# Second phase, VectorE: the tails' reciprocals and norms behind the fifth set's maxima instead of ahead of them

## The chip, the cores and the metric

The kernel runs on one core of a Trainium2 chip. The metric is the time of one execution on the device in microseconds; where several runs of a kernel are given, the median counts. The five engines of the core (TensorE for matmuls and transposes, VectorE, ScalarE, GpSimd, SyncE for transfers) each work through a list of instructions of their own, in order, and wait for each other by semaphores.

## What is computed

32 images become 36 tokens each by a linear map of their patches; 128 text tokens are put behind them, so each batch has 164 tokens of 256 numbers. Then come a causal attention with one head and a second attention with 16 heads whose tokens fall into two classes, each with a residual. Cut to what matters here, the second attention:

```python
sim = (qg_n[None, None] * q_n).sum(-1).mean(-1)
sim = (sim - sim.min()) / (sim.max() - sim.min())
pos = sim > 0.9                                   # the class of a token
logits = jnp.einsum('bqhd,bkhd->bhqk', q * scale, k)
def masked_attn(tok_mask):
    key_mask = jnp.concatenate([jnp.ones((Bx, REG), bool), tok_mask], axis=1)
    l = jnp.where(key_mask[:, None, None, :], logits, -jnp.inf)
    a = jax.nn.softmax(l, axis=-1)
    return jnp.einsum('bhqk,bkhd->bqhd', a, v)
x_pos = masked_attn(pos)
x_neg = masked_attn(~pos)
reg_out = (x_pos[:, :REG] + x_neg[:, :REG]) * 0.5
tok_out = jnp.where(pos[:, :, None, None], x_pos[:, REG:], x_neg[:, REG:])
out = jnp.concatenate([reg_out, tok_out], axis=1).reshape(Bx, Nx, Cx)
return out @ W_proj + b_proj
```

## The kernel before

The first phase (`first_phase`) makes the tokens, the first attention and the rows of queries, keys and values for the second. The second phase (`second_phase`), which the change touches, is the second attention with its projection.

It is a software pipeline over the 32 batches, in steps. Every engine has a list of stages `(lag, total, emit)`; in step s, `run_steps` (line 81) goes through the list and emits each stage for batch s - lag. So the order of the list is the order of the engine's instructions in a step, written out by hand. Four steps are unrolled in a loop from step 8 to 32, the steps before and after are written out, up to step 35.

A batch has 16 heads, handled in eight sets of two. A set is worked on twice: in step n its logits are made in the banks `pA` for the row maxima (VectorE, `a_max`, line 1435), and two steps later again, with the maxima put in, in the banks `pB`, for the exponentials (ScalarE, `e_set`, line 1375). Banks are used in turn: TensorE may write set i + 2 only when the maxima and the exponentials of set i are done (`banks_free`, the semaphores `freed[i]`), and set 0 and 1 of a step wait for sets 6 and 7 of the one before.

TensorE's order in a step (lines 1324 to 1334): sets 0 and 1; in odd steps the projection of a second batch's first 128 rows (`project(2)`, line 1319); the head sums of the second half (`pv_group(1)`, line 1264); the transpose of the maxima (line 1272); sets 2 and 3; the transposes of the head sums (`c1_first`, line 1283, `c1_tail`, line 1290); sets 4 and 5; the head sums of the first half (`pv_group(0)`); the transposes of the normed rows (`c2`, lines 1297 and 1298), below called c2; sets 6 and 7; in even steps the projection of the tails (`project(0)`), in odd steps that of the first batch's rows (`project(1)`). c2 waits for `on_ready[1]`, which the tails' norm counts up.

After c2, ScalarE copies its result into `of` (`of_copy`, line 1369), between the exponentials of sets 5 and 6; then come the exponential of set 6, the copies of the head sums (`os_copy(0)`, lines 1363 and 1364) and the exponential of set 7. GpSimd adds a few columns of `of` (`registers`, line 1072), and `project(1)` waits for that.

VectorE's order in a step: the maxima of sets 0 and 1, residuals of the output (line 1474), the maxima of sets 2 and 3, then for the batch three steps back the reciprocals of the denominators (`denominators`, line 1447) and the norms (`norm`, line 1456), each first for the 128 rows (index 0) and then for the tails of 105 rows (index 1), then the maxima of sets 4 to 7 and the tails' residual (line 1471). The reciprocals wait for the transposes c1, which they read; a norm waits for its own reciprocal.

Of the kernel before, what the change touches and what calls it, by code (L numbers as in the profile page):

```python
# [13 lines left out]
B, D = 32, 256  # L14
# [37 lines left out]
def need(eng, sem, count):  # L52

    if not isinstance(count, int) or count > 0:
        eng.wait_ge(sem, count)
# [863 lines left out]
def second_phase(nc, block, first, keep, scratch, out):  # L919
# [3 lines left out]
    with ExitStack() as ctx:  # L923
# [71 lines left out]
        def pair_of(n, half, k):  # L995

            return half * 2 + k // 2
# [386 lines left out]
        def _(dve):  # L1384
# [57 lines left out]
            def denominators(i):  # L1442
                def emit(n, k, half):
                    r, heads = SHAPES[i]
                    dve.wait_ge(s["c1_done"], 2 * n + 1 + i)
                    t4 = pX[0:r, i, 0:32 * heads].rearrange("p (h e) -> p h e", e=32)
                    dve.reciprocal(rd[0:r, i, 0:heads].rearrange("p (h a) -> p h a", a=1), t4[:, :, 16:17]).then_inc(s["rd_ready"], 1)
                return emit

            def norm(i):  # L1450
                def emit(n, k, half):
                    r, heads = SHAPES[i]
                    dve.wait_ge(s["rd_ready"], 2 * n + 1 + i)
                    need(dve, s["c2_done"], n)
                    t4 = pX[0:r, i, 0:32 * heads].rearrange("p (h e) -> p h e", e=32)
                    dve.scalar_tensor_tensor(out=on[0:r, i, 0:DH * heads].rearrange("p (h d) -> p h d", h=heads), in0=t4[:, :, 0:16],
                                             scalar=con[0:r, C_HALF:C_HALF + 1] if i == 0 else halves[0:r, 1:2],
                                             in1=rd[0:r, i, 0:heads].rearrange("p (h a) -> p h a", a=1).broadcast_to([r, heads, DH]),
                                             op0=ALU.mult, op1=ALU.mult).then_inc(on_ready[i], 1)
                return emit  # L1460

            def residual(part):
                def emit(n, k, half):
                    if k % 2 == (1 if part == 0 else 0):
                        return
                    p, pp = pair_of(n, half, k), k // 2
                    dve.wait_ge(s["f_done"], 3 * p + part + 1)
                    dve.wait_ge(s["hb_ready"], 2 * p + 2)
                    need(dve, st_out[pp], 48 * half)
                    if part == 1:  # L1470
                        dve.tensor_tensor(ot[pp][0:PT, 2, :], pX[0:PT, 1, 0:D], hb[0:PT, 2, :], ALU.add).then_inc(out_ready[1], 1)
                    else:
                        j = part // 2
                        dve.tensor_tensor(ot[pp][:, j, :], pX[:, 0, j * D:(j + 1) * D], hb[:, j, :], ALU.add).then_inc(out_ready[part], 1)
                return emit

            between = {1: [(4, B, residual(0)), (4, B, residual(2))], 3: [(3, B, denominators(0)), (3, B, norm(0)), (3, B, denominators(1)), (3, B, norm(1))],
                       7: [(3, B, residual(1))]}
            run_steps(dve, [(2, 1, clear_b)] + [stage for i in range(NG) for stage in [(0, B, a_max(i))] + between.get(i, [])], 0, *LOOP, NSTEP, 4)

# [59 lines left out]
```

## Time and profile before

| what | us |
|---|---|
| median of 3 runs | 612.03 |
| lowest and highest | 609.67, 612.04 |
| the profiled execution | 612.12 |
| its span, from the first to the last instruction | 610.3 |
| its mean granted TensorE clock | 0.969 |

The profile is of one execution. Times in it count from the start of the span. A step with an even number is followed here from 400.75 to 408.20, one with an odd number from 408.20 to 417.24. The ends of matmuls in a profile are modelled, since they are pipelined; the chain of waits puts a matmul's start where the one before it ends, so it can stand a little behind the start in the order of time.

### The profile page before, as it was taken

What the parts mean: (1) busy time and instruction counts of PE and PEld (TensorE: products, weight loads), DVE (VectorE), ACT (ScalarE), POOL (GpSimd) and SP (SyncE); (2) the same over time, 40 slices, a digit from 0 to 9 for tenths busy, and PEclk for the clock granted to TensorE, in tenths of its full rate; (3) what the DMA queues carried; (4) which work ended last, traced back from release to release, by engine and by line L of the source; (5) the groups of instructions that cost most, each with busy time, mean ns of one, the idle gap of its engine ahead of it and who ended that gap; (6) DMA issues with size and microseconds to landing.
All of it is one profiled execution on the core that took longest, in us unless ns stands there. A gap on an engine that the chain in (4) does not pass through costs nothing.

```text
span 610.3 us, 23874 instructions
## 1 busy us (share of the span) xinstructions
PE 562.5 (92%) x8641; PEld 383.6 (63%) x8641; DVE 418.5 (69%) x1084; ACT 331.6 (54%) x859; POOL 139.5 (23%) x348
## 2 busy tenths in 40 slices
PE   4868899999999999997998999899999999999995
PEld 3655677777777777665775555556656655655653
DVE  0245778888887888875235587778877777888731
ACT  0015355555655555554234566666766766666672
POOL 4010111121112111330200323322223333323320
PEclk9968999999999999998999599999999999999998
DMA  7741144544545543359230223322223332323100
GB/s 232 206 149 48 45 79 94 108 99 89 106 101 104 95 106 67 85 121 166 28 41 2 55 79 96 93 70 83 82 87 93 89 90 81 86 85 89 58 24 23
DMA packets 67369, 53.93 MB, mean 88 GB/s; under 512 B 44568, under 2 KB 56728, under 8 KB 67320
## 3 DMA queue, kind: packets, MB, share of 16 engines
q1 hardware_dynamic: 67320, 53.27, 36.4%
q8 instruction: 31, 0.51, 0.3%
q14 instruction: 18, 0.15, 0.1%
HBM read 30.19 MB, written 18.19 MB: 79 GB/s over the span
## 4 chain that ended last, share of the span: by engine, by line
PE 74%; DVE 9%; issue 4%; ACT 4%; SPq 3%; DMA 3%; POOL 2%; DVEq 0%; POOLq 0%; ACTq 0%
PE pO L1264 12%; PE pP L502 12%; PE pB L1205 10%; PE pX L1319 8%; PE pX L1283 3%; PE pP L472 3%; PE pV L502 3%; PE pS L502 3%; PE pO L185 3%; PE pB L185 3%; PE pT L509 3%; PE pA L1205 2%; PE pX L1297 2%; DVE x L818 2%; PE pV L572 1%
## 5 line engine op out<-in xcount | busy, mean ns | idle before, releaser
L1435 DVE TENSOR_REDUCE mx<-pA 128x3 f32<-128x492 f32 x256 | 159.5, 665 | 73.1 <-PE pA L1205 66.9
L1375 ACT ACTIVATE em<-pB 128x507 f32<-128x507 f32 x256 | 141.8, 592 | 28.5 <-PE pB L1205 28.2
L1205 PE MATMUL pB<-early 51*64 51x169 f16 (+1 forms) x1536 | 94.0, 243 | 5.8 <-DMA early<-mr 1.4
L1205 PE MATMUL pA<-early 50*64 50x164 f16 (+1 forms) x1536 | 91.5, 242 | 0.0
L1205 PEld LDWEIGHTS pB<-early 51*64 51x64 f16 (+1 forms) x1536 | 56.0, 104 | 40.7 <-issue 27.6
L1264 PE MATMUL pO<-em,vm 128*32 128x169 f32 (+1 forms) x2048 | 81.3, 322 | 0.0
L502 PE MATMUL pP<-x2t,wqk 128*128 128x328 f16 x384 | 59.9, 306 | 4.2 <-DVE x2t L866 2.7
L1319 PE MATMUL pX<-wp,of 128*128 128x256 f32 (+2 forms) x256 | 55.8, 412 | 4.7 <-POOL of L1072 3.9
L1264 PEld LDWEIGHTS pO<-em,vm 128*32 128x32 f32 (+1 forms) x2048 | 39.2, 109 | 31.9 <-issue 23.6
L1205 PEld LDWEIGHTS pA<-early 50*64 50x64 f16 (+1 forms) x1536 | 52.7, 106 | 1.7 <-issue 1.7
L502 PEld LDWEIGHTS pP<-x2t,wqk 128*128 128x128 f16 x384 | 35.7, 98 | 25.4 <-issue 5.5
L424 POOL TENSOR_SCALAR ve<-mv 128x3 f32<-128x3 f32 x32 | 6.3, 196 | 187.0 <-DVE mv L813 186.7
L1319 PEld LDWEIGHTS pX<-wp,of 128*128 128x128 f32 (+2 forms) x256 | 30.7, 163 | 17.4 <-POOL of L1072 7.3
L1363 ACT ACTIVATE os<-pO 128x256 f32<-128x256 f32 x64 | 24.8, 387 | 30.9 <-PE pO L1264 30.9
L502 PE MATMUL pV<-wvs,x1t 128*128 128x256 f16 (+2 forms) x384 | 39.7, 274 | 0.0
L710 ACT ACTIVATE qsq<-pP 128x656 f32<-128x656 f32 x16 | 11.5, 717 | 50.3 <-PE pP L502 50.3
L472 PE MATMUL pP<-wt,early 128*128 128x256 f32 x108 | 30.7, 448 | 8.3 <-DMA early<-xt 5.1
L502 PEld LDWEIGHTS pV<-wvs,x1t 128*128 128x128 f16 (+2 forms) x384 | 31.0, 101 | 7.0 <-issue 3.4
L1072 POOL TENSOR_TENSOR of<-of 128x10 f32<-128x10 f32 x32 | 6.7, 210 | 124.0 <-ACT of L1369 124.0
L1369 ACT ACTIVATE of<-pX 128x361 f32<-128x361 f32 x32 | 15.1, 473 | 33.5 <-PE pX L1298 33.5
L818 DVE TENSOR_SCALAR x<-h,mv,rs 128x256 f32 (+1 forms) x64 | 24.0, 417 | 12.9 <-POOL rs L426 12.9
L509 PE MATMUL pT<-con,x 128*128 128x128 f32 (+1 forms) x192 | 26.5, 274 | 6.6 <-DVE x L818 6.6
(174 smaller groups left out, 1004.5 us busy)
## 6 DMA issues: line engine op xcount, KB each, us to landing
q_stack<-qhl SPq DMA_DIRECT2D x64, 84.5 KB, 3.3
k_stack<-khl SPq DMA_DIRECT2D x64, 82.0 KB, 4.8
early<-k_stack SPq DMA_DIRECT2D x64, 82.0 KB
early<-q_stack SPq DMA_DIRECT2D x56, 89.8 KB
vall<-x2t SPq DMA_DIRECT2D x15, 328.0 KB, 4.7
out<-ot SPq DMA_DIRECT2D x16, 256.0 KB
early<-xt SPq DMA_DIRECT2D x9, 384.0 KB, 4.7
h<-txt SPq DMA_DIRECT2D x16, 184.0 KB
```

The lines of the kernel that those rows point to most:

```text
L185: mm = pe.matmul(dst, x[:, i, c, b * T + t:b * T + t + w], wv2[:, j, c, :], start=(m == 0), stop=(m == len(terms) - 1), skip_group_check=True)
L472: mm = pe.matmul(pP[:, n % 2, 0:D], xi[n % 3][:, c, :], wt[:, c, :], start=(c == 0), stop=(c == KE - 1))
L502: mm = pe.matmul(dst, lhs(i, c), rhs(j, c), start=(m == 0), stop=(m == len(terms) - 1), skip_group_check=True)
L509: mm = pe.transpose(pT[:, c, j * P:j * P + w], x[0:w, j, c * P:(c + 1) * P], ident[0:w, 0:w])
L818: dve.tensor_scalar(x[0:w, j, :], rows(n, j), mv[0:w, j, 0:1], rs[0:w, j:j + 1], ALU.subtract, ALU.mult).then_inc(s[ready], 1)
L1205: mm = pe.matmul(bank[c][GAP * m:GAP * m + w, u * rw:(u + 1) * rw], left[k][at:at + rows, slot * lw + c0:slot * lw + c0 + w], right[k][at: ...
L1264: return pe.matmul(pO[32 * q:32 * q + 32, u, G * TQ:(G + 1) * TQ], vm[k][rows, tail * VP + 17 * h:tail * VP + 17 * h + 32], em[rows, 2 * g ...
L1283: mm = pe.transpose(pX[:, 0, a * P:(a + 1) * P], os_[:, a, :], ident)
L1319: mm = pe.matmul(dst, of[b][:, first + c * step:first + c * step + w], wp[:, c, :], start=(c == 0), stop=(c == KC - 1))
L1363: nc.scalar.activation(os_[:, 2 * G:2 * G + 2, :], pO[:, :, G * TQ:G * TQ + P], ACT.Copy)
L1375: nc.scalar.activation(em[:, i, :], pB[i % 2][:, 0:3 * TQ], ACT.Exp).then_inc(freed[i], 1)
L1435: dve.tensor_reduce(mx[k % 2][:, 3 * first:3 * first + 3], pA[first % 2][:, 0:3 * T].rearrange("p (u t) -> p u t", t=T), AX_X, ALU.max).th ...
```

## The change

In VectorE's list of stages the reciprocal and the norm of the tails move from behind the maxima of the fourth set to behind those of the fifth (index 4). The reciprocal and the norm of the 128 rows stay. Every wait and every count of a semaphore stays with its instruction, and the lag stays 3.

```diff
-            between = {1: [(4, B, residual(0)), (4, B, residual(2))], 3: [(3, B, denominators(0)), (3, B, norm(0)), (3, B, denominators(1)), (3, B, norm(1))],
+            between = {1: [(4, B, residual(0)), (4, B, residual(2))], 3: [(3, B, denominators(0)), (3, B, norm(0))], 4: [(3, B, denominators(1)), (3, B, norm(1))],
                        7: [(3, B, residual(1))]}
```

## Rows read from the trace of the kernel before

**Rows 1.** The page, part 1: busy us, share of the span, instructions.
```profile
PE 562.5 (92%) x8641; PEld 383.6 (63%) x8641; DVE 418.5 (69%) x1084; ACT 331.6 (54%) x859; POOL 139.5 (23%) x348
```
**Rows 2.** Stretches: from:to, length, each engine's busy us, granted clock, DMA.
```profile
350.40:590.00 239.60, 231.97 (x5114) 142.33 (x5102) 186.35 (x384) 162.89 (x407) 72.33 (x170) 1.00 0.28 81
...
333.30:350.30 17.00, 16.38 (x251) 9.62 (x254) 8.21 (x16) 8.06 (x20) 4.62 (x10) 0.50 0.18 45
...
406.52:408.37 1.85, 1.85 (x44) 1.03 (x40) 1.46 (x4) 1.85 (x5) 0.21 (x1) 1.00 0.05 6
```
**Rows 3.** Chain of waits, even step: start, us, what.
```profile
404.86 1.16 PE pO L1264 x32
406.02 0.37 PE pX L1297 x2
```
**Rows 4.** Chain of waits, odd step, from c2 to the projection.
```profile
414.69 0.37 PE pX L1297 x2
...
415.19 0.48 ACT of L1369
...
415.86 0.20 POOL of L1072
...
416.11 1.13 PE pX L1319 x4
```
**Rows 5.** Order of time, VectorE, even step; last row: one reduction alone.
```profile
404.90 0.20 DVE L1447 RECIPROCAL rd<-pX 105x8 f32<-105x8 f32 x1
405.13 0.35 DVE L1456 SCALAR_TENSOR_TENSOR on<-pX,halves,rd 105x128 f32<-105x128 f32 x1
405.40 1.24 DVE L1435 TENSOR_REDUCE mx<-pA 128x3 f32<-128x492 f32 x2
...
412.31 0.66 DVE L1435 TENSOR_REDUCE mx<-pA 128x3 f32<-128x492 f32 x1
```
**Rows 6.** Order of time, TensorE's matmuls (PE) and weight loads (PEld), even step.
```profile
405.95 0.44 PE L1297 MATMUL pX<-con,on 128*128 128x128 f32 x2
...
406.12 0.14 PEld L1298 LDWEIGHTS pX<-con,on 105*128 105x128 f32 x1
406.41 0.11 PEld L1205 LDWEIGHTS pB<-early 51*64 51x64 f16 x2 [0.15 <-issue]
...
406.75 0.13 PEld L1205 LDWEIGHTS pB<-early 51*64 51x64 f16 x2
...
408.48 0.14 PEld L1205 LDWEIGHTS pB<-early 51*64 51x64 f16 x2
```
**Rows 7.** Order of time: the tails' norm, then c2, of three passes.
```profile
343.43 0.35 DVE L1456 SCALAR_TENSOR_TENSOR on<-pX,halves,rd 105x128 f32<-105x128 f32 x1
...
354.41 0.35 DVE L1456 SCALAR_TENSOR_TENSOR on<-pX,halves,rd 105x128 f32<-105x128 f32 x1
...
355.22 0.44 PE L1297 MATMUL pX<-con,on 128*128 128x128 f32 x2
...
578.81 0.35 DVE L1456 SCALAR_TENSOR_TENSOR on<-pX,halves,rd 105x128 f32<-105x128 f32 x1
...
579.63 0.44 PE L1297 MATMUL pX<-con,on 128*128 128x128 f32 x2
```
**Rows 8.** Order of time in the drain: the last tails' norm and c2.
```profile
601.70 0.35 DVE L1456 SCALAR_TENSOR_TENSOR on<-pX,halves,rd 105x128 f32<-105x128 f32 x1
...
602.10 0.44 PE L1297 MATMUL pX<-con,on 128*128 128x128 f32 x2 [1.16 <-DVE on L1456]
```
**Rows 9.** Order of time, ScalarE, even step: the copy after c2, the eighth exponential.
```profile
406.52 0.47 ACT L1369 ACTIVATE of<-pX 128x361 f32<-128x361 f32 x1 [0.97 <-PE pX L1298]
...
407.74 0.63 ACT L1375 ACTIVATE em<-pB 128x507 f32<-128x507 f32 x1
```
**Rows 10.** Line 1297's instructions: duration least/median/most ns, first and last start.
```profile
L1297 PE MATMUL pX<-con,on x64: 272/327/472, 345.8 to 602.3; 128*128 128x128 f32 x64
```

## The prediction, made before the changed kernel was run

> **What bounds the kernel now.** I read the page's busy shares first: TensorE is busy for 92% of the span, VectorE for 69% [rows 1]. That is an average over two phases, so the second view is the table of stretches for the second phase: from 350.4 to 590 TensorE is busy for 231.97 of 239.60 us at a granted clock of 1.00, ahead of it lies a stretch at 0.50 [rows 2]. So in the 28 steps concerned TensorE's instruction order is nearly the whole time, and VectorE matters only where TensorE stands still for it. The third view, the chain of waits in order of time, shows which of TensorE's instructions come close to that. In an even step the transposes of the normed rows (c2, line 1297) follow the head sums (line 1264) directly, at 406.02 [rows 3]: there the last norm was early enough. In an odd step c2 starts a chain that leaves TensorE: c2, ScalarE's copy of `of`, GpSimd's add, then the projection at 416.11 [rows 4]. Whatever delays c2 in an odd step delays that projection by the same amount.
>
> The fourth view is the order of time on VectorE [rows 5] beside that of TensorE [rows 6]. The second reciprocal starts at 404.90, the tails' norm at 405.13 and ends at 405.48, the fifth set's maxima start at 405.40. c2's record starts at 405.95. The tails' norm therefore has a margin of 405.95 - 405.48 = 0.47 us. It is the same in the first and in the last of the 28 passes: 355.22 - 354.76 = 0.46 and 579.63 - 579.16 = 0.47 [rows 7].
>
> **The change part by part.** No instruction is added, removed or made longer, no DMA or GpSimd instruction moves; on VectorE three instructions change places. *Ahead*: the fifth set's maxima move from 405.40 to 404.90, where the tails' reciprocal stood. *Back*: the tails' reciprocal and norm start one reduction later. A reduction takes 0.66, but two in a row take 1.24, so the next instruction starts 1.24 - 0.66 = 0.58 after it; the tails' norm and the reduction behind it overlap by the same 0.08 (405.48 against 405.40) [rows 5]. The two that moved back keep their spacing of 0.23, and the sixth set's maxima start where they did, since the same four instructions stand ahead of them.
>
> The price of the reduction in its new place is 0.58 if neighbours overlap as they do now, 0.66 if not. I take 0.58: the overlap of 0.08 stands both behind a reduction and behind a norm.
>
> So the tails' norm ends 0.58 later, at 406.06 in the step shown: 0.11 past the place at which c2 starts now. What a TensorE instruction that stands waiting loses after VectorE's end, the drain shows for this very pair: the norm ends at 601.70 + 0.35 = 602.05, c2 starts at 602.10, 0.05 later [rows 8]. From below the release is bounded by nothing at all; from above by the gate of a logit set, where the sixth set's maxima end at 405.40 + 1.24 = 406.64 and the weight load that waited for it starts at 406.75, so 0.11 [rows 5, 6]. I take 0.05, the same pair of instructions.
>
> Delay of c2 per step: 0.58 + 0.05 - 0.47 = **0.16 us** (0.11 with no release cost, 0.22 with that of the logit sets, 0.30 if the reduction also took its full 0.66).
>
> *What is queued behind c2 on TensorE*: the seventh and eighth sets, then a projection. Does the delay survive them? Odd steps: yes, by the chain above, which has no other wait in it [rows 4]. Even steps need a closer look. The eighth set's first load at 406.75 waits for the sixth set's maxima, which don't move, and so takes up part of the delay: the seventh set starts at 406.41 now, and 0.16 and some 0.24 of its own work later it is 406.81, so along TensorE alone about 0.06 would be left. But ScalarE is the second way. It stands idle for 0.97 until c2 is done, starts `of` at 406.52 and is then busy without a gap to the end of the eighth exponential: 1.85 of 1.85 us, up to 407.74 + 0.63 = 408.37. The second logit set of the next step starts its weight load at 408.48, 0.11 after it, the distance of a gate [rows 2, 6, 9]. All of that moves by 0.16 with c2. So even steps lose the whole 0.16 as well.
>
> *What is gained*: the fifth set's maxima end 0.50 earlier. They free the bank of the seventh set, but c2 stands ahead of that set in TensorE's order and is itself later, so nothing comes of it.
>
> *How many steps*: c2 runs in 32 passes (64 instructions, two each) [rows 10]. The last three lie in the drain, with no maxima behind them, and do not change. The first lies in the stretch at half clock [rows 2] and has a margin of 2.0, from 343.43 + 0.35 to 345.8 [rows 7, 10], which covers the 0.58. 28 are left: 28 x 0.16 = **4.5 us**. The profiled execution took 612.12 (span 610.3 and 1.8 around it), 0.09 from the median of 612.03; both give **616.5**, +0.7%.
>
> **The rivals.** *A, nothing shows*: the cover is larger than the records say, because TensorE's record of c2 starts later than the moment from which the norm would have been late. Price 0, 612.1. For it: 0.16 is a small overshoot, a third of the margin. Against it: in the drain c2's record starts 0.05 behind the norm, so its start follows a wait closely [rows 8]. The Trainium skill, "Perfetto Trace Analysis", section "Identifying Performance Opportunities", says that improving a kernel means improving the most-contended engine; by that rule a different order on VectorE, which is not that engine, would give A's time. The trace agrees on which engine is the fullest, but a margin of 0.47 against a move of 0.58 is not seen in a busy share.
>
> *B, even steps absorb*: the eighth exponential does not gate the second set, and only 0.06 of an even step's delay is left. 14 x 0.16 + 14 x 0.06 = 3.1, so 615.2, at the border of what can be told from no change. Against it: ScalarE's stretch without a gap and the 0.11 [rows 2, 6, 9].
>
> *C, faster*: the pause of 0.15 ahead of the seventh set (weight load at 406.41, the one before it ends at 406.12 + 0.14 = 406.26) is a wait for the fifth set's maxima, which end earlier now. Then up to 28 x 0.15 = 4.2 come back, 607.9 if c2 itself lost nothing. It decides only where the maxima's end plus its release is later than 406.26; now that is 405.40 + 0.66 + 0.11 = 406.17 [rows 5, 6], so the gate is open by then.
>
> *D, slower than the sum*: release and slot at their upper ends, 28 x 0.30 = 8.4, so 620.5, or 28 x 0.22 = 6.2, 618.3. Against it the drain's 0.05.
>
> *E, the clock*: the added pauses cost TensorE its clock. The granted clock stays at 1.00 through all 28 steps though each has short pauses already, and it was 0.50 for 17.0 us just ahead of them [rows 2]. One more such stretch costs at most half of its 17 us, so up to 625. The Trainium skill, "TensorE: Matmul & The Clock Gate", section "A second HAM failure mode: psum-queue depth-cycling", tells of short pauses between groups of matmuls that let the clock swing; no run here shows it so far.
>
> That the change doesn't do what it says is no case: the lag of the moved stages stays 3, and the list puts them behind the fifth reduction.
>
> **How the numbers follow.** Forecast 616.5, 0.72. A 0.09, B 0.08, C 0.03, D 0.06, E 0.02. A measurement tells about 0.5% (3.1 us) from no change, so the border lies at 615.1. Faster holds C and is 0.03. Same holds A, half of B and a part of the forecast, because its 4.5 us clears the border by only 1.4 us and the runs of before lie within 2.4 us of each other: 0.09 + 0.04 + 0.07 = 0.20. Slower is the rest, 0.77. The range reaches from B less 1.2 us of the runs' scatter, 614.0, to D's smaller price, 618.3; A, C, E and the dearer half of D stay outside, some 0.18.
>
> **What would show each step.** In the profile after: VectorE's order is reduction, reciprocal, norm, reduction, reciprocal, norm, reduction; the moved norm ends about 0.58 later behind its step's third set; c2's start lies 0.05 behind that norm, put down to VectorE line 1456 in 28 passes instead of to issue; the head sums still end as long after the third set as now; in odd steps `of`, the add and the projection follow at the old distances; in even steps the second set still starts 0.11 behind the eighth exponential. The prediction is wrong if c2's distance from the head sums' start stays as it is (A), if two consecutive steps together grow by clearly less than 0.32 (B), or if the granted clock falls (E).

## The result, and the profile after

The changed kernel took 614.43 us (median of 20 runs, 611.2 to 616.92) against 612.03 of the kernel before (20 runs too, 607.58 to 614.74); the ratio of their runs is 1.0061, with a 95% interval of 1.0041 to 1.0080. That is 3.7 us slower (2.5 to 4.9). The ratio is not the quotient of the two medians, which lie only 2.40 us apart. Forecast were 616.5 us and +0.7%, with a range from 614.0 to 618.3; the measured time lies near its lower end. One of the nine executions of experiment 5 below took 1091.35 us; it counts in the median given there, but not in the ratio.

The page of the changed kernel, part 1 (busy us, share of the span, instructions), answers to [rows 1], its table of stretches to [rows 2]:

```profile
PE 562.7 (91%) x8641; PEld 383.0 (62%) x8641; DVE 418.1 (68%) x1084; ACT 331.9 (54%) x859; POOL 139.8 (23%) x348
...
350.70:590.00 239.30, 227.64 (x5041) 139.57 (x5035) 184.72 (x381) 159.74 (x399) 72.31 (x169) 1.00 0.28 81
```

Every engine is busy for as long as before. In the stretch of the steady steps TensorE works 227.64 of 239.30 us instead of 231.97 of 239.60, at the same granted clock of 1.00: it waits more.

How much more is read from the places of c1 (the transposes of the head sums, line 1283) in the chain of waits: from an even step to the odd one, then back. First the kernel before, then the changed one:

```profile
403.24 0.63 PE pX L1283 x4
411.91 0.63 PE pX L1283 x4
419.73 0.63 PE pX L1283 x4
```

```profile
404.00 0.63 PE pX L1283 x4
412.83 0.63 PE pX L1283 x4
420.82 0.63 PE pX L1283 x4
```

8.67 and 7.82 have become 8.83 and 7.98 (7.99 in these rounded rows): 0.16 more in each, in even steps and in odd ones. These two intervals are what the experiments below are read by.

Order of time of an even step of the changed kernel, engine by engine: VectorE, TensorE's weight loads (PEld), ScalarE. It answers to [rows 5, 6, 9]:

```profile
405.66 0.66 DVE L1435 TENSOR_REDUCE mx<-pA 128x3 f32<-128x492 f32 x1
406.24 0.20 DVE L1447 RECIPROCAL rd<-pX 105x8 f32<-105x8 f32 x1
406.47 0.35 DVE L1456 SCALAR_TENSOR_TENSOR on<-pX,halves,rd 105x128 f32<-105x128 f32 x1
...
406.87 0.20 PEld L1297 LDWEIGHTS pX<-con,on 128*128 128x128 f32 x2 [0.43 <-DVE on L1456]
...
407.51 0.13 PEld L1205 LDWEIGHTS pB<-early 51*64 51x64 f16 x2
...
407.97 0.62 PEld L1319 LDWEIGHTS pX<-wp,of 128*64 128x64 f32 x8 [0.21 <-ACT of L1369]
...
409.40 0.14 PEld L1205 LDWEIGHTS pB<-early 51*64 51x64 f16 x2 [0.22 <-issue]
...
407.44 0.47 ACT L1369 ACTIVATE of<-pX 128x361 f32<-128x361 f32 x1 [1.13 <-PE pX L1298]
...
408.67 0.62 ACT L1375 ACTIVATE em<-pB 128x507 f32<-128x507 f32 x1
```

The fifth set's maxima stand at 405.66, which is 1.66 behind c1 instead of 2.16, and the reciprocal behind them starts 0.58 later. The tails' norm ends at 406.82, and c2's load starts at 406.87, now put down to VectorE's line 1456. In the kernel before the same load stood here:

```profile
405.95 0.20 PEld L1297 LDWEIGHTS pX<-con,on 128*128 128x128 f32 x2 [0.27 <-issue]
```

The pause ahead of it has grown from 0.27 to 0.43, and c2 starts 2.87 behind c1 instead of 2.71. The eighth set's load (407.51) has not moved: it stands 3.51 behind c1, as it did at 406.75 [rows 6]. ScalarE's pause ahead of its copy has grown from 0.97 to 1.13 [rows 9], and the second set of the next step still starts 0.11 behind the eighth exponential (409.29 to 409.40).

The odd step in the chain of waits, which answers to [rows 4]:

```profile
414.51 0.65 DVE mx L1435
415.15 0.13 DVE rd L1447
...
415.30 0.36 DVE on L1456
...
415.71 0.44 PE pX L1297 x2
...
416.27 0.48 ACT of L1369
...
417.19 1.13 PE pX L1319 x4
```

The chain now comes to c2 from VectorE: reduction, reciprocal, norm. Before, it came from TensorE's head sums. Behind c2 nothing has changed: from c2 to the projection it takes 1.48. Before, it was 1.42 by the chain, which entered c2 at 414.69, 0.07 behind its record in the order of time.

All passes at once, by the instructions of line 1297 and what ended the idle time before them, which was "issue: 8.5, 31" and "DVE on L1456: 2.5, 2" in the kernel before:

```profile
  DVE on L1456: 14.6, 30
  issue: 1.1, 3
```

The first number is the idle time in us, the second how often. 28 passes have gone over from the one to the other, and the norm's share has grown by 12.1 us, 0.43 for each. The name alone would prove nothing: in experiments 2 and 3 the profile puts the pause down to this norm just as often (30 times), and there it has its old length of 0.27 and c2 its old place.

### The profile page after: what moved, and what is told of

Read it like the earlier page. It is cut to its first block, busy times and chain, and to the rows that moved or that the text cites. A ratio compares the mean times of both kernels' runs of the same rounds, so it can differ in the third digit from the quotient of the medians.

```text
span 615.1 us, 23874 instructions
## 1 busy us (share of the span) xinstructions
PE 562.7 (91%) x8641; PEld 383.0 (62%) x8641; DVE 418.1 (68%) x1084; ACT 331.9 (54%) x859; POOL 139.8 (23%) x348
## 4 chain that ended last, share of the span: by engine, by line
PE 69%; DVE 14%; issue 5%; ACT 4%; DMA 3%; SPq 3%; POOL 2%; DVEq 0%; POOLq 0%; ACTq 0%
PE pP L502 11%; PE pB L1205 9%; PE pX L1319 8%; PE pO L1264 7%; PE pP L472 3%; PE pX L1283 3%; DVE mx L1435 3%; PE pV L502 3%; PE pS L502 3%; PE pO L185 3%; PE pB L185 3%; PE pT L509 3%; PE pA L1205 2%; PE pX L1297 2%; DVE on L1456 2%
## 5 line engine op out<-in xcount | busy, mean ns | idle before, releaser
L1435 DVE TENSOR_REDUCE mx<-pA 128x3 f32<-128x492 f32 x256 | 161.9, 664 | 76.6 <-PE pA L1205 70.8
L1205 PE MATMUL pB<-early 51*64 51x169 f16 (+1 forms) x1536 | 91.3, 243 | 5.3 <-ACT em L1375 1.2
L1205 PE MATMUL pA<-early 50*64 50x164 f16 (+1 forms) x1536 | 88.3, 241 | 0.1
L472 PEld LDWEIGHTS pP<-wt,early 128*128 128x128 f32 x108 | 24.2, 230 | 13.4 <-DMA early<-xt 5.2
```

The source lines that it names most:

```text
L472: mm = pe.matmul(pP[:, n % 2, 0:D], xi[n % 3][:, c, :], wt[:, c, :], start=(c == 0), stop=(c == KE - 1))
L1205: mm = pe.matmul(bank[c][GAP * m:GAP * m + w, u * rw:(u + 1) * rw], left[k][at:at + rows, slot * lw + c0:slot * lw + c0 + w], right[k][at: ...
L1435: dve.tensor_reduce(mx[k % 2][:, 3 * first:3 * first + 3], pA[first % 2][:, 0:3 * T].rearrange("p (u t) -> p u t", t=T), AX_X, ALU.max).th ...
```

## The experiments

All ratios are to the kernel before, run on the same chip beside it; each new kernel was executed 4 to 12 times. The diffs from experiment 2 on, other than that of experiments 7 and 8, show only the entries of a list that change, not its whole line. "Theory T" is the prediction's: the cost is that c2 stands waiting for the tails' norm, and nothing else.

**1. The order stays, the wait is split.** VectorE keeps the order of the changed kernel. On TensorE the two transposes of the 128 rows wait for their own norm, and only the third transpose waits for the tails'.

```diff
-                pe.wait_ge(on_ready[1], held(n + 1))
+                pe.wait_ge(on_ready[0], held(n + 1))
                 for c in range(KC):
                     pe.transpose(pX[:, 0, c * P:(c + 1) * P], on[:, 0, c * P:(c + 1) * P], ident)
+                pe.wait_ge(on_ready[1], held(n + 1))
                 mm = pe.transpose(pX[:, 0, OFT:OFT + TT], on[0:TT, 1, 0:P], ident[0:TT, 0:TT])
```

> The changed order on VectorE stays; on TensorE c2's two transposes of the 128 rows wait for the first norm alone, and only its third transpose waits for the tails' norm. Theory T (the whole cost is that c2 stands waiting for the tails' norm): the third transpose starts 0.28 behind c2's first, later than the tails' norm ends, so nothing waits; steps of 7.82 and 8.67 as in the kernel before, ratio to before 1.000, about 612. Rival W (the cost lies in VectorE's new order itself, such as the fifth reduction running beside other readers or the tails' reads of their bank coming later): steps stay at 7.98 and 8.83, ratio 1.006.

Measured: 610.09 us, ratio 0.9997 (0.9978 to 1.0015); intervals 7.82 and 8.67. One odd step, VectorE and TensorE in the order of time (the edit adds a line, so numbers from there on are one higher):

```profile
409.96 0.66 DVE L1436 TENSOR_REDUCE mx<-pA 128x3 f32<-128x492 f32 x1
410.54 0.20 DVE L1448 RECIPROCAL rd<-pX 105x8 f32<-105x8 f32 x1
410.77 0.35 DVE L1457 SCALAR_TENSOR_TENSOR on<-pX,halves,rd 105x128 f32<-105x128 f32 x1
...
411.01 0.44 PE L1297 MATMUL pX<-con,on 128*128 128x128 f32 x2
411.29 0.26 PE L1299 MATMUL pX<-con,on 105*128 105x105 f32 x1
```

VectorE does exactly what it does in the changed kernel, and the tails' norm ends at 411.12, 0.11 past c2's start at 411.01. But the transpose that needs it starts at 411.29 anyway. The whole cost is gone: W, a cost of the order itself, falls.

**2. The reduction stays ahead, the norm comes sooner.** Both reciprocals first, then the first norm, the fifth set's maxima and the tails' norm.

```diff
-3: [(3, B, denominators(0)), (3, B, norm(0)), (3, B, denominators(1)), (3, B, norm(1))],
+3: [(3, B, denominators(0)), (3, B, denominators(1)), (3, B, norm(0))], 4: [(3, B, norm(1))],
```

> VectorE's order after the fourth set's maxima: both reciprocals, the first norm, the fifth set's maxima, the tails' norm. The fifth reduction stands ahead of the tails' norm as in the changed kernel, and starts at the same place, but the tails' reciprocal runs in the pause in which the first norm waits for its own reciprocal. Theory T: the tails' norm ends 0.35 later than before (0.58 less the 0.23 saved), which is inside the margin of 0.47 less a release of 0.06, so c2 starts where it did: steps 7.82 and 8.67, ratio 1.000. Rival W (it costs to have the fifth reduction ahead of the tails' norm): ratio 1.006.

Measured: 609.57 us, ratio 0.9982 (0.9955 to 1.0009); intervals 7.82 and 8.67.

```profile
410.62 0.31 DVE L1447 RECIPROCAL rd<-pX 128x16 f32<-128x16 f32 x2
410.90 0.48 DVE L1456 SCALAR_TENSOR_TENSOR on<-pX,con,rd 128x256 f32<-128x256 f32 x1
411.30 0.66 DVE L1435 TENSOR_REDUCE mx<-pA 128x3 f32<-128x492 f32 x1
411.88 0.34 DVE L1456 SCALAR_TENSOR_TENSOR on<-pX,halves,rd 105x128 f32<-105x128 f32 x1
...
412.35 0.20 PEld L1297 LDWEIGHTS pX<-con,on 128*128 128x128 f32 x2 [0.27 <-DVE on L1456]
```

The second reciprocal delays nothing: both take 0.31 together, and the first norm starts 0.28 behind the first of them, as it did with one. The tails' norm ends at 412.22, 0.13 ahead of c2, which keeps its old place 2.71 behind c1 (409.64). The fifth reduction stands ahead of the tails' norm and costs nothing, so W falls here too.

**3. Only the norm behind the reduction.**

```diff
-3: [(3, B, denominators(0)), (3, B, norm(0)), (3, B, denominators(1)), (3, B, norm(1))],
+3: [(3, B, denominators(0)), (3, B, norm(0)), (3, B, denominators(1))], 4: [(3, B, norm(1))],
```

> Only the tails' norm behind the fifth set's maxima, its reciprocal stays ahead. The pause of 0.12 in which the norm waited for its reciprocal is filled by the reduction, so the norm ends 0.47 later than before instead of 0.58. Theory T: c2 is late by 0.47 + 0.06 - 0.47 = 0.05 to 0.06 per step; steps 7.87 and 8.72, in 28 steps 1.4 to 1.7 us, ratio 1.002 to 1.003. Rival W: ratio 1.006, as with both moved.

Measured: 610.0 us, ratio 0.997 (0.9947 to 0.9993); intervals 7.82 and 8.67, as before. T expected 0.05 to 0.06 more per step, and none came:

```profile
411.59 0.20 DVE L1447 RECIPROCAL rd<-pX 105x8 f32<-105x8 f32 x1
411.70 0.62 DVE L1435 TENSOR_REDUCE mx<-pA 128x3 f32<-128x492 f32 x1
412.24 0.34 DVE L1456 SCALAR_TENSOR_TENSOR on<-pX,halves,rd 105x128 f32<-105x128 f32 x1
...
412.64 0.44 PE L1297 MATMUL pX<-con,on 128*128 128x128 f32 x2
```

Behind the short reciprocal the reduction took 0.62 and its slot was 0.54, not 0.58. So the norm ended at 412.58, 2.65 behind c1 (409.93) where it had been 2.24: 0.41 later. c2 started 0.06 after it, in its old place 2.71 behind c1. That 0.06 is the release, so by these rows no margin is left, and any later norm would delay c2. W, which wanted 1.006, falls again. That the ratio lies a little below 1 is not explained by the steps, which are unchanged.

**4. All four behind the fifth set's maxima.**

```diff
-3: [(3, B, denominators(0)), (3, B, norm(0)), (3, B, denominators(1)), (3, B, norm(1))],
+4: [(3, B, denominators(0)), (3, B, norm(0)), (3, B, denominators(1)), (3, B, norm(1))],
```

> All four, both reciprocals and both norms, behind the fifth set's maxima. Theory T: what counts is only how much stands ahead of the tails' norm, and that is the same as in the changed kernel; c2 starts 0.06 behind the tails' norm, steps 7.98 and 8.83, ratio 1.006 to 1.007. Rival P (the cost grows with the number of instructions put behind the reduction, or the first norm gates something of its own): the ratio is well above 1.007, up to twice the cost, 1.012.

Measured: 623.02 us, ratio 1.0199 (1.0168 to 1.0231); intervals 9.14 and 8.29, so 0.47 more in each. T missed this by a factor of three. P had the direction, though its upper end of 1.012 was passed too. VectorE's order of time shows why:

```profile
413.14 1.25 DVE L1435 TENSOR_REDUCE mx<-pA 128x3 f32<-128x492 f32 x2 [1.28 <-PE pA L1205]
414.60 0.67 DVE L1435 TENSOR_REDUCE mx<-pA 128x3 f32<-128x492 f32 x1 [0.21 <-PE pA L1205]
...
416.10 0.35 DVE L1456 SCALAR_TENSOR_TENSOR on<-pX,halves,rd 105x128 f32<-105x128 f32 x1
...
416.51 0.44 PE L1297 MATMUL pX<-con,on 128*128 128x128 f32 x2 [0.40 <-DVE on L1456]
```

VectorE stood idle for 0.21 ahead of the reduction until TensorE had made its set, and the overlap of 0.08 with the reduction before it was lost. That makes 0.29 on top of 0.16, so 0.45 of the 0.47 measured. c2 still starts 0.06 behind the norm. So T had to be widened (T2): a reduction that moves forward costs its slot, and besides whatever it then waits for its own input.

**5. One instruction back ahead, to fill that wait.**

```diff
-3: [(3, B, denominators(0)), (3, B, norm(0)), (3, B, denominators(1)), (3, B, norm(1))],
+3: [(3, B, denominators(0))], 4: [(3, B, norm(0)), (3, B, denominators(1)), (3, B, norm(1))],
```

> The first reciprocal stays ahead of the fifth set's maxima, the first norm and both of the tails' instructions go behind them. With all four behind it, the reduction stood 0.21 idle until its set was done, and c2 was late by 0.47 instead of 0.16. Theory T2 (a reduction in an earlier place costs its slot, and besides what it waits for its own set): the reciprocal with the pause behind it, 0.28, fills that wait nearly wholly, so c2 is late by 0.16 to 0.19; steps near 8.00 and 8.85, ratio 1.007 to 1.009. Rival P (the cost grows with the number of instructions behind the reduction): three of four behind, late by about two thirds of the way, 0.35 or more, ratio 1.015 or more.

Measured: 614.43 us, ratio 1.0070 (1.0049 to 1.0091); intervals 8.00 and 8.85, as T2 has it:

```profile
410.08 0.25 DVE L1447 RECIPROCAL rd<-pX 128x16 f32<-128x16 f32 x1
410.37 0.67 DVE L1435 TENSOR_REDUCE mx<-pA 128x3 f32<-128x492 f32 x1
410.96 0.48 DVE L1456 SCALAR_TENSOR_TENSOR on<-pX,con,rd 128x256 f32<-128x256 f32 x1
```

The reduction starts 1.27 behind c1 (409.10), as it did in experiment 4 (414.60 and 413.33), but the reciprocal has been done by then. Three instructions behind it cost 0.02 more than two, where P wanted at least 0.19 more, so P falls.

**6. Two reductions ahead of the tails.**

```diff
-3: [(3, B, denominators(0)), (3, B, norm(0)), (3, B, denominators(1)), (3, B, norm(1))],
+3: [(3, B, denominators(0)), (3, B, norm(0))], 5: [(3, B, denominators(1)), (3, B, norm(1))],
```

> The tails' reciprocal and norm behind the sixth set's maxima, two reductions later than before. Theory T: the sixth set is done by then, so the reduction costs its slot of 0.58 once more; c2 is late by 0.16 + 0.58 = 0.74 per step, steps 8.56 and 9.41, 28 x 0.74 = 20.7, ratio 1.034. Rival S (the earlier maxima give part of it back, since they free the banks of the seventh and eighth sets): clearly less than the second 0.58, ratio below 1.030.

Measured: 630.05 us, ratio 1.0325 (1.0290 to 1.0360); intervals 9.41 and 8.56, to the hundredth as expected:

```profile
406.83 1.24 DVE L1435 TENSOR_REDUCE mx<-pA 128x3 f32<-128x492 f32 x2
...
408.63 0.44 PE L1297 MATMUL pX<-con,on 128*128 128x128 f32 x2 [0.68 <-DVE on L1456]
```

The two reductions follow each other without a pause, so the sixth set was done in time, and its slot came on top in full. Nothing was given back by the banks that came free sooner, so S falls.

**7 and 8. ScalarE's copies behind the eighth exponential, in the kernel before and in the changed one.** This asks how the delay goes through even steps.

```diff
-            between = {1: [(3, B, os_copy(1)), (1, B, mt_copy)], 5: [(3, B, of_copy)], 6: [(2, B, os_copy(0))]}
+            between = {1: [(3, B, os_copy(1)), (1, B, mt_copy)], 5: [(3, B, of_copy)], 7: [(2, B, os_copy(0))]}
```

> The kernel before, with ScalarE's two copies of the first half's head sums behind the eighth exponential instead of ahead of it. Theory G (in even steps the eighth exponential gates the second logit set of the next step): it ends about 0.4 earlier, the second set starts 0.10 earlier, and the interval from an even to an odd step falls from 8.67 to 8.57, the other stays 7.82; 14 x 0.10 = 1.4 us, ratio 0.998. Rival N (TensorE's own path sets the start of that set): 8.67 and 7.82, ratio 1.000.

> The changed kernel with the same move on ScalarE. Theory G: the delay of c2 in even steps loses its second way, and along TensorE only some 0.06 of it is left; the interval from an even to an odd step falls from 8.83 to 8.64, the other stays 7.98; against the kernel before 14 x 0.16 - 14 x 0.03 = 1.8 us, ratio 1.003. Rival N: 8.83 and 7.98, ratio 1.006.

Measured: 609.15 us, ratio 0.9967 (0.9948 to 0.9987), intervals 8.51 and 7.82 in the kernel before; 610.37 us, ratio 0.9988 (0.9962 to 1.0014), intervals 8.62 and 7.98 in the changed one. c1 in the chain of the first, then of the second:

```profile
417.06 0.63 PE pX L1283 x4
425.57 0.63 PE pX L1283 x4
433.39 0.63 PE pX L1283 x4
```

```profile
417.24 0.63 PE pX L1283 x4
425.86 0.63 PE pX L1283 x4
433.84 0.63 PE pX L1283 x4
```

G holds, N falls. The eighth exponential did gate the second set; without it even steps are shorter by 0.16. 0.10 were expected, but the second set now starts 0.18 behind the first, less than the 0.24 that the prediction had taken for the work of one set. And the delay that c2 hands on in an even step falls from 0.16 to 0.11, while an odd step keeps its 0.16. Where the 0.11 comes from shows in the order of time of experiment 8:

```profile
421.06 1.25 DVE L1435 TENSOR_REDUCE mx<-pA 128x3 f32<-128x492 f32 x2 [0.43 <-PE pA L1205]
...
421.20 0.62 PEld L1319 LDWEIGHTS pX<-wp,of 128*64 128x64 f32 x8 [0.21 <-ACT of L1369]
...
422.43 0.14 PEld L1205 LDWEIGHTS pB<-early 51*64 51x64 f16 x2
```

The tails' projection waits for ScalarE's copy of c2, as in the changed kernel above; that makes the next step's first set 0.09 late (4.97 behind c1 instead of 4.88). Its second set then starts 0.12 behind the end of the eighth set's maxima (422.31), the distance of a gate; these are late with c2 as well, and they add the little that is left.

**9. A version that beats both.** Experiment 2 showed that the second reciprocal can hide in the pause of the first, experiment 7 that the copies can go last. Together, with all four ahead of the fifth set's maxima as in the kernel before:

```diff
-5: [(3, B, of_copy)], 6: [(2, B, os_copy(0))]}
+5: [(3, B, of_copy)], 7: [(2, B, os_copy(0))]}
-3: [(3, B, denominators(0)), (3, B, norm(0)), (3, B, denominators(1)), (3, B, norm(1))],
+3: [(3, B, denominators(0)), (3, B, denominators(1)), (3, B, norm(0)), (3, B, norm(1))],
```

> The kernel before with two moves: ScalarE's copies of the first half's head sums behind the eighth exponential, and on VectorE both reciprocals ahead of both norms (so that the second fills the pause of the first norm), all four ahead of the fifth set's maxima. Theory G: VectorE's chain is 0.23 shorter, the sixth set's maxima end 0.23 earlier and the eighth set no longer waits; in even steps that gives some 0.09 beyond the 0.16 of the move on ScalarE, so the interval from an even to an odd step falls from 8.67 to 8.42, the other stays 7.82, since there the chain through GpSimd sets the projection; 14 x 0.25 = 3.5 us, ratio 0.994 to 0.995. Rival N (another gate stands just behind, the eighth set's maxima): 8.51 as with the move on ScalarE alone, ratio 0.997.

Measured: 605.66 us, ratio 0.9912 (0.9883 to 0.9941); intervals 8.46 and 7.82. The eighth set no longer waits, but the tails' projection does, for ScalarE's copy:

```profile
418.45 0.62 PEld L1319 LDWEIGHTS pX<-wp,of 128*64 128x64 f32 x8 [0.21 <-ACT of L1369]
```

so 0.05 of the second move's 0.09 came through. N is right in part: the next step's second set starts at 419.67, 0.11 behind the end of the eighth set's maxima (419.56). The steps account for 14 x 0.21 = 2.9 us; the ratio says 5.4 (3.6 to 7.2). Part of the rest may be the stretch at half clock ahead of the steps, where more of the clock was granted in this execution. Its row in the table of stretches (granted clock third from the end) stands against the 0.50 of [rows 2]:

```profile
333.00:350.00 17.00, 16.06 (x340) 10.11 (x336) 11.29 (x24) 11.08 (x27) 4.91 (x11) 0.75 0.23 65
```

The clock of this stretch also differs where no such edit was made: over the 17 us of [rows 2] it was 0.51 in the changed kernel and 0.71 in experiment 5. Over whole executions the mean granted clock was 0.975 for the six of this kernel and 0.970 for the eleven of the kernel before beside it. Whether the edit did that is not settled, so only the 2.9 us are shown to be its own.

## Why the prediction was right

**The bound.** What the change costs follows c2, as the reading of [rows 3 to 6] had it. Experiment 1 is the proof: with VectorE's order left as in the changed kernel and only c2's wait taken apart, the ratio is 0.9997.

**The margin.** 0.47 from [rows 5 to 7] was right: in experiment 3 the norm ended 0.41 later and the release took the other 0.06, at no cost.

**The slot.** 0.58 was right behind a norm. It is 0.54 behind a reciprocal that doesn't hold up the reduction (experiment 3).

**The release.** 0.05 from the drain [rows 8] was right: 0.05 to 0.06 in all 28 passes, not the 0.11 of the logit sets. Of D's two upper ends neither came.

**The delay per step.** 0.16 forecast, 0.16 measured in both kinds of step. That even steps carry it too rested on ScalarE's stretch without a gap [rows 2, 9], and experiment 8 showed the carrier: taken away, 0.11 is left. B falls. Its 0.06 for TensorE's own path was wrong both ways: up to the eighth set nothing is left of the delay, since a set takes 0.18 and not 0.24, but the prediction left out that the tails' projection waits for ScalarE's copy, and that wait brings back 0.09. The stated 0.16 did not hang on this.

**The sum.** 28 x 0.16 = 4.5 against 3.7 (2.5 to 4.9) measured: the interval takes it in, with the forecast near its upper end. It takes in B's 3.1 as well, so the time alone could not have told the two apart; the intervals from c1 to c1 do. From the second to the thirtieth c1 the changed kernel took 588.78 - 352.79 = 235.99, the one before 584.53 - 352.51 = 232.02, so 3.97 more. The missing half microsecond lies in one step early in the loop that waits in both for the rows with the maxima, which come by transfer. From c1 to c1 that step took 9.59 before and 9.29 after, 0.30 less instead of 0.16 more. The prediction had taken all 28 steps as alike. That a later TensorE waits less for the transfer would explain it, but is not shown: in experiment 2, where c2 is not late, the same step took 9.00.

**The rivals.** A (nothing shows) is outside the measured interval, and c2 moved. C (faster) fell: the fifth set's maxima came 0.5 sooner and nothing took that up, in experiment 6 not even with two of them. E (the clock): 1.00 through all steps, as before.

**The rule on the most-contended engine.** By the Trainium skill ("Perfetto Trace Analysis", "Identifying Performance Opportunities") TensorE was the engine to look at, and the trace agrees with 92%. That a new order on VectorE would then cost nothing was the prediction's inference from the rule, and it fell: the instruction that delays TensorE is one of VectorE's, which is 69% busy, and it had a margin of 0.47. Share and margin are different things.

**What the prediction put too broadly.** It priced the reduction in its new place by its slot alone, without asking whether its set is ready there. It was, because the first reciprocal and norm had kept VectorE busy until then: with them gone (experiment 4) the same reduction waits 0.21 and the cost is three times as high.

## What to carry to other kernels

An engine that is idle for a third of the time can still set the end: for each instruction that another engine waits for, read the margin between its end and the waiter's start, and compare a move with that margin, not with the idle share. A move costs the slots that come ahead of the instruction, plus whatever these then wait for their own input, plus the release, less the margin; and it is worth a look whether the waiter needs all of what it waits for, since splitting a wait in two gave the whole cost back here. What a delay does behind the waiter is read from all engines that it releases: in even steps its whole 0.16 went on through ScalarE's exponentials, and 0.11 of it by other waits where these were out of the way.

## What was not expected of the hardware

A second reciprocal behind the first delayed nothing: the two together took 0.31 where one took 0.25, and the norm still started 0.28 behind the first (experiment 2). A reduction that followed a reciprocal closely took 0.62 instead of 0.66 and gave way after 0.54 (experiment 3). In these rows durations on VectorE thus depend by some hundredths on the neighbour ahead, which matters where a margin is as thin as here.
